# Relation layers of a graph network: gathers held back by their buffer alone, with a GpSimd iota behind each four

**Trace summary.** How to read it: one execution, slowest core, us unless ns; L and a number is a source line. 1 busy time by engine, 2 the same in 40 slices (tenths; PEclk the granted TensorE clock), 3 DMA queues, 4 the chain that set the end, 5 groups by cost and what they waited for, 6 DMA issues and landing times.

```text
span 3560.4 us, 81047 instructions
## 1 busy us (share of the span) xinstructions
PE 2730.3 (77%) x24551; PEld 1800.5 (51%) x24552; DVE 2236.0 (63%) x7930; ACT 1324.8 (37%) x2936; POOL 1219.4 (34%) x1269
## 2 busy tenths in 40 slices
PE   3346666666889998588888887888888878888887
PEld 1323333333555667355555555555555555555555
DVE  6678888887545436355656654666665656565665
ACT  0147777776323220233333333333333333333332
POOL 3020000000000000355555553555555545555554
PEclk9568888988999999799999998999999999999999
DMA  1010000001111102644444444444444454444443
GB/s 24 19 58 34 36 36 36 36 36 51 50 35 36 30 22 73 175 119 122 120 121 123 120 119 111 123 120 120 124 119 124 111 129 120 124 119 124 118 125 81
DMA packets 240378, 313.35 MB, mean 88 GB/s; under 512 B 41586, under 2 KB 213725, under 8 KB 240269
## 3 DMA queue, kind: packets, MB, share of 16 engines
q1 hardware_dynamic: 199596, 225.59, 23.8%
q0 software_dynamic: 40672, 86.39, 8.7%
HBM read 268.23 MB, written 43.59 MB: 88 GB/s over the span
## 4 chain that ended last, share of the span: by engine, by line
PE 25%; DMA 15%; issue 10%; POOL 3%; another core or an unknown queue 3%; DVE 3%; ACT 1%; SPq 0%; DVEq 0%; POOLq 0%; ACTq 0%
DMA arena<-pair,arena 15%; PE psum L2264 8%; PE psum L2277 7%; PE psum L2288 4%; PE psum L2241 4%; POOL arena L2181 3%; PE psum L2254 1%; DVE arena L2453 1%; DVE arena L2459 1%; DVE arena L2449 1%; PE psum L2222 0%; PE psum L2215 0%; DMA arena<-in_gbase 0%; DVE arena L2489 0%
## 5 line engine op out<-in xcount | busy, mean ns | idle before, releaser
L2181 POOL DMA_INDIRECT arena<-pair,arena x1212 | 1161.0, 958 | 937.4 <-DMA h<-h 383.0
L2459 DVE SCALAR_TENSOR_TENSOR arena<-psum,arena,work 128x304 f32<-128x304 f32 x606 | 428.6, 708 | 702.1 <-DMA h<-h 477.6
L2395 ACT ACTIVATE arena<-psum 128x512 f16<-128x512 f32 x303 | 180.8, 597 | 1135.6 <-remote 830.2
L2277 PE MATMUL psum<-arena 128*128 128x304 f16 x3939 | 566.0, 294 | 15.0 <-issue 12.8
L2264 PE MATMUL psum<-arena 128*128 128x304 f16 x2424 | 369.1, 295 | 202.8 <-DMA arena<-pair,arena 158.8
L2453 DVE TENSOR_SCALAR arena<-arena 128x304 f16<-128x304 f16 x2121 | 481.3, 299 | 0.0
L2241 PE MATMUL psum<-arena 128*32 128x256 f16 x7272 | 368.6, 278 | 140.3 <-issue 131.2
L2277 PEld LDWEIGHTS psum<-arena 128*128 128x128 f16 x3939 | 360.9, 98 | 188.8 <-issue 75.8
L2392 ACT ACTIVATE arena<-psum 128x1024 f16<-128x1024 f32 x303 | 308.8, 1019 | 225.1 <-DMA h<-h 107.7
L2264 PEld LDWEIGHTS psum<-arena 128*128 128x128 f16 x2424 | 212.9, 98 | 338.0 <-issue 241.5
L2288 PE MATMUL psum<-arena 128*128 128x152 f32 (+1 forms) x2496 | 375.8, 296 | 6.1 <-DVE arena L2459 3.7
(11 more groups left out here) (288 smaller groups left out, 3308.1 us busy)
## 6 DMA issues: line engine op xcount, KB each, us to landing
work<-inverse SPq DMA_DIRECT2D x606, 152.0 KB
arena<-pull SPq DMA_DIRECT2D x303, 224.0 KB
pull<-rows SPq DMA_DIRECT2D x101, 224.0 KB
arena<-pair,arena POOLq DMA_INDIRECT x1212
h<-work SPq DMA_DIRECT2D x8, 640.0 KB
h<-h POOLq DMA_DIRECT2D x8, 640.0 KB, 6.7
pair<-arena SPq DMA_DIRECT2D x12, 256.0 KB
x_pad<-arena SPq DMA_DIRECT2D x1, 1600.0 KB, 7.2
```

The lines of the kernel that those rows point to most:

```text
L2181: e.indirect_dma_start(out=t.msg[:, j, k].rearrange("p h f -> p (h f)"), out_offset=None, in_=d[f"pair_{l}"].rearrange("n h f -> n (h f)") ...
L2277: m = e.matmul(p.psum[:, 1, 0:KEYS], t.smsg[:, j % 2, tile, half, :], t.soh[:, j % 2, tile, :], start=(tile == 0 and half == 0), stop=(til ...
L2459: e.scalar_tensor_tensor(t.agg[h % 2][:, :, k % BATCH, :], p.psum[:, k % 2, 0:KEYS].rearrange("p (r w) -> p r w", r=REL), t.back[:, l:l + ...
```

**Timings so far.**

| | before |
|---|---|
| median of 3 runs, us | 3563.2 (3561.05 to 3563.73) |
| the profiled execution, us | 3562.18, with a span of 3560.4 |
| TensorE matmul busy | 2730.3 us, 77% |
| VectorE busy | 2236.0 us, 63% |
| ScalarE busy | 1324.8 us, 37% |
| GpSimd busy | 1219.4 us, 34% |
| DMA | 313.35 MB, mean 88 GB/s over the span |

**Task.**

```python
def _fast_rgcn_layer(x, src, tgt, edge_type, W_r, root_r, bias_r):
    seg = tgt * R + edge_type
    msg = x[src]
    agg = jax.ops.segment_sum(msg, seg, num_segments=N * R).reshape(N, R, d)
    cnt = jax.ops.segment_sum(jnp.ones_like(edge_type, dtype=x.dtype), seg, num_segments=N * R).reshape(N, R, 1)
    agg = agg / jnp.clip(cnt, 1.0, None)
    out = jnp.einsum('nrd,rdo->no', agg, W_r)
    return out + x @ root_r + bias_r
```

**Modification.** The gathers of a pair now wait once, for `s_mm` to show that the gathered group eight pairs earlier is summed, the one that used the same place of the buffer. The counter's start goes from 4 to 16 so that the compared value stays positive; the other waits on it use the same constant and mean what they meant. Behind the four gathers of each pair GpSimd writes 1,024 numbers of 16 bits to one partition of memory that is free in these layers, and holds each such iota for the one before it.

```diff
-MM0, EV0, AD0 = 4, 2, TURN
+MM0, EV0, AD0 = TURN, 2, TURN
+PAUSE = 1024
...
+    t.pause = p.h16[0:1, :, :, :].rearrange("p b h f -> p (b h f)")[:, 0:PAUSE]
...
-    s_ga, s_gv = p.sem("slots_filled"), p.sem("slots_taken")
+    s_ga, s_gv, s_rest = p.sem("slots_filled"), p.sem("slots_taken"), p.sem("paused")
...
     @block.gpsimd
     def _(e):
+        e.sem_inc(s_rest)
         e.iota(t.iota, [[1, KEYS]], base=0, channel_multiplier=0,
                allow_small_or_imprecise_dtypes=True).then_inc(s_io, 1)
...
             for j in pairs:
                 summed = turn * TURN + (MM0 + l * NG + 2 * j)
+                held(e, s_mm, summed - 2 * TP + 1, passed)
                 for k in range(GT):
-                    if k == 0:
-                        held(e, s_mm, summed - 3, passed)
-                    elif k == 2:
-                        held(e, s_mm, summed - 2, passed)
                     e.indirect_dma_start(
                         out=t.msg[:, j, k].rearrange("p h f -> p (h f)"), out_offset=None,
                         in_=d[f"pair_{l}"].rearrange("n h f -> n (h f)"),
                         in_offset=bass.IndirectOffsetOnAxis(ap=t.pick[:, j * GT + k:j * GT + k + 1], axis=0)
                     ).then_inc(s_got[j], 16)
+                held(e, s_rest, turn * TP + (l * PAIRS + j + 1), passed)
+                e.iota(t.pause, [[1, PAUSE]], base=0, channel_multiplier=0,
+                       allow_small_or_imprecise_dtypes=True).then_inc(s_rest, 1)
```

**Estimate beforehand.** TensorE was taken to bound the relation layers, with GpSimd the next limit at 6.26 us a pair. 303 pairs times 0.33 us saved 100 us, less some 20 us, giving 3,483 us, range 3,430 to 3,560 us.

**After the run.** The kernel now needs 12.7% more time.

The changed kernel takes 4,017.6 us (median of 8 runs, 4009.25 to 4020.88) where the kernel before takes 3,562.1 us in the same comparison: a ratio of 1.1275, with a 95% interval of 1.1263 to 1.1288. It is 455 us slower. The profiled execution has a span of 4,015.4 us, 455.0 us over the span before.

What follows compares the result with a forecast made beforehand.

Steps and rivals of the forecast that it cites:

- TensorE sets the pace: In the three relation layers TensorE bounds the kernel, with bursts of four gathers 6.59 us apart, one for each pair.
- its wait for gathers that had not landed: At TensorE's first sum over gathered rows: 158.8 us, 0.52 us for each of 303 pairs, should nearly vanish.
- GpSimd's cycle: Gathers, iota and gaps of one pair on GpSimd: 6.26 us, 0.33 us under the present spacing.
- gaps of 0.30 us: On GpSimd, one after the last gather and another after the iota, each 0.30 us of the pair's cycle.
- the next limit: In the relation layers GpSimd, at 6.26 us a pair, would bound the kernel, close behind TensorE's own work.
- The unexplained gaps: TensorE's gaps that no semaphore explains may grow once it waits less; with dense transfers, reason to take back some 20 us.
- a gain of 100: Over the relation layers, 303 pairs times 0.33 us saved is 100 us.
- The 131.2 us at the slot matmuls: TensorE's idle time ahead of the slot matmuls before the change, in gaps that no semaphore explains.
- The strongest way to the other side: Free gathers push against inverse and slot-matrix loads, iota overholds GpSimd: 0.1 us more a pair, 3,593 us; slower 0.11.
- the saving that I counted: In the relation layers: 100 us from shorter pair spacing, with some 20 us taken back.

**Why the prediction was wrong.**

**The main cause.** The change lets GpSimd issue sixteen gathers in a run, as a rule, with pauses of 1.14 us between each four, where before it paused some 1.85 us behind each four. Some 5 us into such a run the other engines slow down, though nothing that they wait for is missing in the profile: in one stretch TensorE started 4.7 matmuls per us beside the gathers and 11.2 per us when they rested, and VectorE began up to 6.9 us after the sum that it waited for had ended. The kernel took 4,018 us in place of 3,562. The time follows the pause. With the iota taken away (a gap of 0.30 us) the kernel took 4,478 us; with the iota of 1,024 (1.14 us) 4,018 us; with one of 1,920 (1.88 us) 3,527 us. With the gathers replaced by short iotas it took 3,138 us. With each gather carrying half the bytes it took 4,015 us, the same as the change. So what matters is that gathers run, and how closely they follow one another, and neither the iota nor the moved waits nor the bytes.

Point by point:

- *TensorE sets the pace, and its wait for gathers that had not landed, 158.8 us, would vanish.* The wait did vanish: none is left in the profile after. But the pace of 6.59 us a pair was not that of TensorE's own work. Without gathers it started 10,475 matmuls in the millisecond from 2,000 us, against 8,270 in the kernel before; by these counts its own work is an estimated 5.2 us a pair.
- *GpSimd's cycle would be 6.26 us.* It was 5.85 us. The iota was well sized (an estimate of 0.97 us, 0.986 measured), but I put gaps of 0.30 us on both sides of it, and the trace has about none ahead of it and 0.16 us behind. The miss matters, as a shorter cycle is the worse one here.
- *GpSimd would become the next limit.* Wrong. It was busy 38% of the span and stood idle for 1,090.2 us ahead of its gathers, once for 13.27 us, until the next list of indices was ready: a list is renewed once its pairs are summed, and TensorE was slow to sum them. Only with the iota of 1,920 numbers did GpSimd set the pace.
- *The unexplained gaps may grow, a part of some 20 us taken off a gain of 100.* This is the step that failed: the term was put at a part of 20 us, and nothing in the sum tied it to how closely the gathers follow one another. TensorE's gaps without a recorded wait grew from 170.2 to 370.9 us in five groups of matmuls. The 131.2 us at the slot matmuls were the gathers' doing already: with no gathers at all 16.8 us are left, 15.4 of them in two gaps. The trace before had the sign. From 1,600 us on, 106.6 of the 127.7 us of gaps at the slot matmuls begin 4 to 6 us after the first gather of a burst, with single matmuls 0.72 us apart, and hardly any begin in its first 4 us. The price also isn't in the idle time alone. TensorE's busy time rose by 360.9 us, through matmuls that overlap less and a granted clock that fell from 0.98 to 0.90 over the millisecond from 2,000 us; the two shares are not parted.
- *The strongest way to the other side: free gathers push against the other loads and the iota holds GpSimd too long, 3,593 us.* The direction was right, but by another road and about fifteen times the size of that loss. The DMA engines' share was low beside the gathers (0.27), and the iota on the kernel before changed next to nothing (a ratio of 0.9984), while without it the changed kernel was 460 us slower.

**A signal that comes late.** The gathers hold up more than TensorE's own stream. Each of the 606 sums is followed by one scaling on VectorE, which waits for nothing but the counter of finished sums. The time from where both the sum and VectorE's previous instruction had ended to the start of that scaling, by the traces: 0.65 us on the mean in the kernel before, 1.53 in the changed one, 1.95 without the iota, and with the gathers replaced by short iotas never over 0.04. (The sums' ends are modelled, but without gathers they fit the starts within 0.1 us.) Within the changed kernel alone, none of the 164 scalings that had no gather start in the 6 us before was over 0.04 us late; the other 442 were 2.11 us late on the mean. So it isn't only that TensorE has no instructions to run.

What the deeper lead was worth can be read as well. With gathers four pairs ahead, but still one burst for each pair, the wait for landings was gone and the kernel took 3,615 us, 1.5% more than before: even there the gaps took more than the wait had cost. So the saving that I counted was not to be had by a lead alone.

What stays open is through what the gathers hold the engines up. The gaps are labelled only as time without a recorded wait. The Trainium skill, "Runtime: NRT & Kernel Launch", section "Instruction fetch mechanics", says that each engine's instructions arrive by a DMA queue that its sequencer drives. As far as the profile records such packets, the traces speak against this path. From 1,600 to 2,100 us the changed kernel started 3,526 matmuls where the kernel before started 4,301, and in neither does the profile show a packet on an instruction queue in that time. The changed kernel's queues there (packets, MB, share of the 16 DMA engines):

```profile
q1 hardware_dynamic: 26767, 33.52, 27.1%
q0 software_dynamic: 7681, 15.74, 11.6%
```

Over the whole span both kernels have 58 and 52 packets on their two instruction queues. The runs do not part GpSimd's making of a gather from the DMA engines' handling of it either.

**What to carry to other kernels.**

A stream of small indirect DMAs has a price on engines that don't touch it, and it is not linear: with four gathers per 6.6 us the kernel stands 450 us above one without gathers (3,588 against 3,138 us in one comparison, the wait for landings among it), and with four per 5.85 us inside runs of sixteen it stands another 455 us higher. Before taking away waits that look like slack on the issuing engine, look whether another engine's unexplained gaps line up with its bursts, a few microseconds behind their start; those waits may be the pacing that keeps the rest fed. Where gathers must run ahead, pace them by work that costs nothing else, and try two or three lengths of the pause: the pacing work itself should be short, since one iota of 4 us stopped VectorE for as long.

**What the runs showed of the hardware.**

- Issue gaps began about 5 us after the first gather of a run (2231.01 to 2235.87 with pauses of 1.14 us, 2382.63 to 2387.59 with none), and TensorE started matmuls in steps of about 0.72 us, in the run without pauses later of 1.4 us.
- Beside gathers a finished sum on TensorE reached VectorE late: by 1.53 us on the mean and 6.94 us at most in the changed kernel, by 18.0 us in the run of gathers shown without the iota, and by no more than 0.04 us without gathers.
- With 128 rows a gather the kernel takes the same time at 256 as at 512 bytes a row (4,014.9 and 4,017.6 us), and GpSimd issues one of 64 rows in 0.91 us in place of 0.95.
- The Trainium skill, "SBUF — State Buffer", section "SBUF: two separate sides", says that a compute operation can't be slowed by a DMA, as their ports are apart. The measured effect is that indirect DMAs slow TensorE's stream, from 10,475 matmuls in a millisecond without them to 6,852 with them; no row shows whether this goes through those ports. For the time, the measurement decides.
